# New tables of turns between the two slots of a seven-layer mixed network on one core

### Which function is being tuned?

```python
def step(h, inp):
    dAt, dBxt, ct = inp
    h = dAt * h + dBxt
    return (h, jnp.einsum('bdn,bn->bd', h, ct))
...
x = x + mamba(norm(x)); x = x + moe0(norm(x)); x = x + linear(norm(x)); x = x + moe0(norm(x))
x = x + retention(norm(x)); x = x + moe1(norm(x)); x = x + latent(norm(x)); x = x + moe1(norm(x))
```

### What was edited?

Only the five strings of `TURNS` are replaced. Their lengths and their counts of 0 and 1 stay (4485 turns of TensorE, 4349 of VectorE, 3216 of ScalarE, 408 of Pool, 737 of SyncE), so every engine issues the same instructions with the same waits, in another interleaving of the two slots. The new strings come from a search over interleavings, with durations of this program's trace and with a rule that a product of VectorE and one of Pool with wide SBUF operands do not overlap. No function differs.

```diff
--- before.py
+++ after.py
@@ -141,123 +141,123 @@
 TURNS = {
     "tensor":
-        "111111011110011100010110110000111111110001000101110000000000011110000001100001111100010101010101010010111110011110000000"
-        "011101000001000000000000000000000001000010000100001000001100111000010000100100000100000100111000001000000101110000100001"
...
+        "111101100111100000111111011000111111111000001011100000111010010010011000010011101000111110000000010111011000101110000011"
+        "110001101000001001000100100000000100001000010000100001000000001010011111000011110000100111010011001011100110101010111000"
...
     "vector":
-        "111101101101101111110110011111110000000000001000010000100000000000010010010000000000000000000000000000111110101101110111"
-        "100001111111111011011011001101100110110011011001100110011001100110011001100110011000000100100100001000011100100000000001"
...
+        "101110011011111101100111111111001000100001000100001000000000000001001100110010011000010000001100100000011001100000011111"
+        "101101101111011111100111101111011111111111111011001100110000000000000000010000100001000010000110000001000010000000000000"
...
     "scalar":
-        "000000000000001010101110110100101110101010000011100000001100000110101010101010100000011110111011111011101010000000000010"
-        "000010000010000010000010000010001110101000010000000001000100000000000000000000000001111111111011111111110011111011111111"
...
+        "000000000000000101101110111000110111010101010010011110010001001110010001000000000011101111000011011111111011010110100100"
+        "010000100000100000100000000000000000010101001011111101110011100000000000000000000000000000000000111111111111111011111110"
...
     "gpsimd":
-        "001100000000000000001111111110101010101010100000000011011111111101011101100011001111011000100111011000000000000000000010"
-        "000000000000000101111111111111011011101111111111111111010011001111011000100111011000000000000000000010000000000000000011"
-        "100111111111111110111111111111001011111100111011111000100111011000000000000000000010000000000000010011011111111111111111"
-        "111111111111111001011100011100110100011100110101",
+        "001100000000010100100100111111111111000000000000000011111011111111111001000011100111011000100111011000000000000000000010"
+        "000000000000000011100111011111111111000111100111111111111111011100011111001011100000000000000000011000000000000000001000"
+        "011100011111110011111111111111111111111111011111100011001111011000000000000000000010000000000000000101111111111111101011"
+        "101111111111111111000111001111110000111100110110",
     "sync":
-        "100000000000000100110000000000000001111111111010011111101100110011001100110010000000000000001011011111111111111111111111"
...
-        "00001111100110101",
+        "100000000000001010100001000110000110000110111111111111111110100111000000000000000000000000001011011111111111111111111111"
...
+        "00001111100111001",
 }
```

More of the change, by code:

```diff
@@ L143 @@
     "tensor":
-        "111111011110011100010110110000111111110001000101110000000000011110000001100001111100010101010101010010111110011110000000"
-        "011101000001000000000000000000000001000010000100001000001100111000010000100100000100000100111000001000000101110000100001"
-        "000001110100000000011111111111101100000111111100110111111111110110000000000000000100001000010000100000001011101100000111"
-        "111111110000010111011100111100100000010011000000000000011111100111011101111110010100000000101101100010010001001000001000"
@@ L148 @@
[L148 to L179, removed]
@@ new lines @@
+        "111101100111100000111111011000111111111000001011100000111010010010011000010011101000111110000000010111011000101110000011"
+        "110001101000001001000100100000000100001000010000100001000000001010011111000011110000100111010011001011100110101010111000"
+        "000000000000000000000000000000100111111111111011000001111110001101111000000001000011100000000000010000100000001111001111"
+        "111000001111111111111111111111111000001101000000000000000000000000000000111110010100000000100110001001000100000000000000"
@@ new lines @@
+        "101100100101101111101101111111111011011111100111101101000000010010001001111000000000000000011111011000101011001111111010"
+        "000000111111111111111100000100000001100001001001101001001001001001001001110111110010101001010101010110101001101010100011"
+        "010100101000000101000000001101011011111010000111111111111111100000110111011100110110010011000001011111001100000000000000"
+        "111111111110011110110110011011010111011011011011000100000110101001110101010100101011001010101110100101101011111101011111"
@@ new lines @@
+        "111001010010000010111100000000000000011111010101011000000010001100111111111010011001000111011000111111110010111011011011"
+        "011101101110110111011011101101101101011101000001100001111110010010110011001101111100011100101101010100011101101000111010"
+        "101010100110000000000000000000100000110111000001100000111100000000111001100001001000100100000000100001000010000100000000"
+        "000000011100000011000011111110001110000000000000000000000000000000011100100000111110000010010000000000000000000000000000"
@@ new lines @@
+        "010001000010101001001000101101000100001010101000101011001110000100111011101101111111010111111111111111100011000000000101"
+        "110001011100010010000010000010001101010110101100111111111111111110110000001101111111111111100000000001001100101111110000"
+        "000000000000000111011111111101111111111111111001111110100000000101000001011100010000000000000000000011111011010111110100"
+        "001111111111111111110000101110000001100101001101001001010010100101010100101001110111110010101000110101010110010001001000"
@@ new lines @@
+        "110101000100000101000000100010101011111111011111111110111111111101111101110011000000000100111111010000000000000000001111"
+        "101100101101011100111111111111101110101110010001110110001111111100101101110111010111101101110101111011011101011001111100"
+        "000000111110001111111111111111111111111111111111111100010101101101110110111011011101101110110111011011110110000110000011"
+        "110100101000111010000000000000000000000000000000011001111111011000111010001101011101000111010101010001100000000000000000"
@@ new lines @@
+        "000000000000000010011111110000001011100011110000000000000000000010000000000000001110010000011111100000100100000000000010"
+        "010011011100100011010000001110010100100101010101010100101001001010010011101000100111000011010111100001011101011111110101"
+        "111111111111111111100110000000001001110010111001010010111000111111100011111111111111111111111111111111111000000011111100"
+        "100011100011100011111111101111001111011111111111111111000001001101001000000000000000000000000011111011111100111010110011"
@@ new lines @@
+        "010101010110101100101010100011010010000000110101001101010101100101011101111101001001111111111111111110000010110011001110"
+        "010101010101011101111101111101111101111101111101110011000000101111100110000000111110110110110110110110110011011011011011"
+        "001101101100010000011010101110110110101011101101110101011111111010111111111001010100000101111000000000000000011111001010"
+        "110001100110000011001111111111010010000011011100101111111110010110110110111010111101101110110111011011101101110101100000"
@@ new lines @@
+        "011011100011111111111111000111010101110101101111001111001101100010100000010001111101010010001110000000011101010010000100"
+        "001000010000100001010011101000100001001111110000111100000000000000011000011001101000010000101010010101001001110011111000"
+        "001011100111111110111111101111111111111111111111111000100000100000000000000001000010000100101011101100000111111111110000"
+        "010111110110011110011110111100101110011110011111001100000000101100000111011100100000000000000111011111011110111101111011"
@@ new lines @@
+        "110111101111001101000000101000010111000100000111110010110101010101010110001010110001010110001010110010101011001010100001"
+        "100101011111111101100100001011111111111111111100000100101001110010010100001010000111001111111111111111111111100110010100"
+        "110111110111011000000000101101111010000000000000000000011111110111011011010110110101101101111110110111100011001111111111"
+        "111111111100000101010101010111001001011100101011100101100011111000000000011111001011010101011010110101101011001011010110"
@@ new lines @@
+        "101010110101001000001101010011101101101101110011011101101111101110111111100111001001001000010000010000000011101101101111"
+        "101111101111101111101111101111101110110000000",
+    "vector":
+        "101110011011111101100111111111001000100001000100001000000000000001001100110010011000010000001100100000011001100000011111"
+        "101101101111011111100111101111011111111111111011001100110000000000000000010000100001000010000110000001000010000000000000"
```

(80 more changed lines are left out.)

62 lines of the change are left out of this document (removed).

### What does the profiler show before the change?

One profiled execution on the slowest core, in us unless ns is written; L12 is line 12 of the kernel. 1 busy time (PEld: TensorE's weight loads), 2 busy tenths in 40 slices (PEclk: granted clock), 3 DMA queues, 4 the chain that ended last, 5 costly groups with the idle time before them and its releaser, 6 DMA issues.

```text
span 5536.1 us, 59724 instructions
## 1 busy us (share of the span) xinstructions
PE 4198.8 (76%) x22316; PEld 2100.7 (38%) x22316; DVE 3915.4 (71%) x7151; ACT 2348.7 (42%) x3087; POOL 953.2 (17%) x413
## 2 busy tenths in 40 slices
PE   4578787878777777787779577968778678669769
PEld 2124434334243343442425243524334235416316
DVE  6998866365789986546687997675577898864563
ACT  3334242433665424254375342524547353244344
POOL 2632000000333300000052330000024530000000
PEclk8878887778898877898889787979889888879789
DMA  3311111111221111101121220121112210201100
GB/s 137 107 62 32 39 22 34 20 27 22 69 65 62 59 35 22 39 19 23 28 89 33 68 76 18 22 40 22 29 51 75 75 62 5 56 19 22 40 19 5
DMA packets 129585, 241.90 MB, mean 44 GB/s; under 512 B 16657, under 2 KB 52497, under 8 KB 122769
## 3 DMA queue, kind: packets, MB, share of 16 engines
q1 hardware_dynamic: 129296, 238.09, 16.3%
HBM read 208.53 MB, written 29.49 MB: 43 GB/s over the span
## 4 chain that ended last, share of the span: by engine, by line
PE 30%; DVE 23%; ACT 7%; issue 4%; DMA 3%; POOL 1%; SPq 1%; DVEq 0%; POOLq 0%; ACTq 0%
DVE arena L1555 6%; PE bank L1800 5%; PE bank L1790 5%; ACT arena L1688 4%; PE bank L1637 3%; DVE arena L825 2%; PE bank L1611 2%; DVE bank L817 2%; PE bank L1061 2%; PE bank L1051 2%; PE bank L788 1%; DMA parts<-arena 1%; PE bank L1537 1%; DMA arena<-parts 1%; DVE small L501 1%
## 5 line engine op out<-in xcount | busy, mean ns | idle before, releaser
L834 POOL TENSOR_TENSOR arena<-arena 128x1024 f32<-128x1024 f32 x256 | 767.3, 2999 | 900.2 <-DVE arena L825 899.3
L1555 DVE TENSOR_REDUCE arena<-bank 128x2 f32<-128x1024 f32 (+3 forms) x768 | 788.1, 1083 | 164.2 <-PE bank L1543 110.1
L1688 ACT ACTIVATE arena<-bank 128x1024 f32<-128x1024 f32 (+3 forms) x768 | 693.4, 919 | 448.0 <-PE bank L1611 303.1
L523 POOL TENSOR_TENSOR small<-small,mhalf 128x4 f32<-128x4 f32 x120 | 127.6, 1063 | 3636.0 <-DVE small L506 3635.9
L788 PE MATMUL bank<-arena,consts 128*128 128x512 f32 x1024 | 571.9, 692 | 204.7 <-POOL arena L834 204.7
L825 DVE TENSOR_TENSOR_SCAN arena<-arena,bank 128x1024 f32<-128x1024 f32 x256 | 583.8, 2283 | 22.7 <-PE bank L788 13.2
L1537 PE MATMUL bank<-arena 48*128 48x512 bf16 (+3 forms) x1536 | 335.8, 454 | 290.3 <-DVE arena L1555 261.5
L1811 ACT ACTIVATE arena<-bank,weights 128x512 f32<-128x512 f32 x512 | 348.3, 687 | 472.5 <-PE bank L1790 463.4
L1790 PE MATMUL bank<-arena,weights 128*128 128x512 f32 x1024 | 516.1, 624 | 18.8 <-ACT arena L1811 18.7
L1800 PEld LDWEIGHTS bank<-weights,arena 128*128 128x128 f32 x4096 | 476.2, 192 | 63.4 <-issue 63.0
L1800 PE MATMUL bank<-weights,arena 128*128 128x128 f32 x4096 | 483.3, 276 | 9.2 <-DVE arena L1824 9.1
(11 more groups left out here) (277 smaller groups left out, 5593.1 us busy)
## 6 DMA issues: line engine op xcount, KB each, us to landing
arena<-rows_dram SPq DMA_DIRECT2D x512, 256.0 KB, 3.2
parts<-arena SPq DMA_DIRECT2D x128, 192.0 KB, 4.2
arena<-parts SPq DMA_DIRECT2D x128, 192.0 KB
arena<-parts SPq DMA_DIRECT2D x128, 128.0 KB
arena<-in_tables SPq DMA_DIRECT2D x32, 256.0 KB, 2.8
arena<-parts SPq DMA_DIRECT2D x128, 64.0 KB
weights<-in_wts SPq DMA_DIRECT2D x1, 7644.0 KB, 27.8
X<-in_x SPq DMA_DIRECT2D x8, 256.0 KB, 2.8
```

What stands on the lines that cost most here:

```text
L834: g.tensor_tensor(BX(s, n), BX(s, n), CB(s, n).unsqueeze(1).to_broadcast([P, 2, T]), ALU.mult).then_inc(c.raises("state_c"), 1)
L1555: v.tensor_reduce(minus_max(s)[:, qt, 2 * a2:2 * a2 + 2], both_banks(s, k, n), AXX, ALU.max, negate=True).then_inc(c.drains(2 * k + 1), 1)
L1688: a.activation(quad_probs(s, kt, two, n), both_banks(s, 0, n), ACT.Exp, scale=SCORE_SCALE).then_inc(c.drains(1), 1)
```

### How long did it take before?

| | |
|---|---|
| time, median of 3 | 5549.18 us (5547.69 to 5550.0) |
| the profiled execution | 5537.84 us, span 5536.1 us |
| granted TensorE clock, mean | 0.841 |
| TensorE busy | 4198.8 us (76%) |
| VectorE busy | 3915.4 us (71%) |
| ScalarE busy | 2348.7 us (42%) |
| Pool busy | 953.2 us (17%) |

### What was expected?

VectorE was taken to bound the kernel in the Mamba stretches. From 5549 us, about 30 us for fewer L817 stalls and 5 us for the remaining reordering were subtracted, giving 5514 us, range 5445 to 5575.

### Did it help?

Run time stayed within half a per cent, down by 0.4%.

The kernel with the new strings takes 5528.34 us (median of 16 runs, 5518.02 to 5545.4), the one before 5548.83 us (16 runs beside them): a ratio of 0.996, 95% interval 0.995 to 0.997, or 20 us faster. The prediction said 5514 us.

What follows compares the result with a forecast made beforehand.

Steps and rivals of the forecast that it cites:

- The mechanism: Mamba stretches: L817 issued after Pool's L834 begins takes 2.96 us, not 1.23; such stalls total 83 us of VectorE time.
- The stalls taken away: Mamba products: starting L817 ahead of Pool's product could take away perhaps 60 of the 83 us of VectorE stalls.
- The share on the path: About half of the removed L817 stalls lie on the path, between a 28% lower bound and nearly full VectorE: about 30 us.
- Pool's waiting: Pool's products in Mamba: about 166 us of stalls, costing little because Pool mostly idles for the scan.
- The rest of the reordering: Attention and experts, where TensorE and VectorE alternate on the chain: a gain of about 5 us, with a wide spread.
- strongest case for the other side: Outside Mamba, drifting waits idle TensorE or VectorE some 60 us more than stalls save: 5575 us; chance of slower 0.25.
- the same instructions: Whole kernel: the change moves no work; each engine issues the same instructions, so only idle time and mutual hold-ups can change.

### Why was the prediction right in its direction, and how its sum missed?

**The main cause.** The new tables make the kernel faster because VectorE's product L817 waits for Pool's product L834 less often. Of its 256 instances, 48 took over 1.5 us instead of 1.23 before and 19 do now, 46 us less in all (396.8 to 350.8). With L817 reading its first operand from PSUM instead of SBUF, so that it no longer waits for Pool (and the result is no longer the reference's), the old tables took 5450 us and the new ones 5487 us. The ratio of new to old tables is thus 0.996 with the collisions and 1.0068 without: fewer collisions of this product are worth a factor of 0.989, some 59 us, and the rest of the new interleaving costs 37 us. The 20 us measured are what is left. The single profiled executions put the two at 36 and 26 us. They also show where: until slot 0 has ended its third sequence the new order leads by 41 us with the collisions (4026 against 4067) and by 4 without (3977 against 3981), with 38 us less of L817's stalls in that part; behind it, it loses 31 us with them and 30 without. Pool's own waiting can't be the gain, since it grew: L834 has a mean of 3048 ns after, 2999 ns before.

**The mechanism, right.** The prediction read from two pairs of instructions that the engine that starts second waits for the first to end, inside its own instruction, and that the stalls of L817 add up to 83 us. With one operand of L817 in PSUM all its 256 products took 1.23 us and Pool's 2.39. The scan L825, with one operand in SBUF and one in PSUM, took 2.28 us in every kernel, collisions or not. The Trainium skill, "SBUF — State Buffer", section "Who interferes with whom", states this as a lock: VectorE's second input comes through the read port that it shares with GpSimd, and an instruction with at most one SBUF input, outside the 2-port perf modes, does not contend. The traces agree: L817 has a mean of 1553 ns with two SBUF inputs and 1228 ns with one. One input is not enough by itself, though: L727, a TENSOR_SCALAR with a single input in SBUF, began at 125.95 us in the kernel after, while Pool's product ran until 128.23, and took 2.84 us instead of 0.69.

**The stalls taken away, too high.** 60 of the 83 us were to go; L817 lost 46. Other instructions of VectorE got new collisions (L602 rose from 52.8 to 60.9 us), so its busy time fell by 33 us.

**The share on the path, too low.** The prediction valued a stall at half its length, between the 28% of the chain and a full engine. The 28% set 110 us on the chain against all 397 us of L817; but the chain of the kernel before starts only at 1800.54 us, and of the 219 us that L817 is busy from there on, 110 are half. Taken away altogether, 83 us of VectorE's stalls, with Pool's, gave 92 us. Until slot 0 ends its first sequence, 34 us of stalls gave 47 us (1367 to 1320); from there to the end of its third, 36 gave 39 (2700 to 2661); behind that, 12 us gave 2 (1469 to 1467). So a stall was worth about its whole length where most of them are. That value holds Pool's waiting too, which had been put down as costing little, and a granted clock that rose from 0.838 to 0.846; how large a part each is was not measured by itself.

**The rest of the reordering, wrong in sign.** It was given a gain of 5 us; it cost 37. This is the step that failed, and the predicted 5514 us lies near the measured 5528 by luck: this error and the undervalued stalls go against each other. The rest holds other collisions as well: with L817's waits gone from both orders, L602, L727, L733 and L856 of VectorE are still busy 17 us more in the new one (122 against 105.5). Most of the loss is in one place. New tables until slot 0 has ended its third sequence and old ones from there took 5497 us, 45 us less than the old tables throughout beside it (5542) and some 24 us less than the new ones; the reverse took 5573 us, 31 us more than the old ones. That last stretch takes 1500 us in the new order and 1469 in the old. The prediction's strongest case for the other side, an interleaving that idles TensorE or VectorE outside Mamba by 60 us more than it saves, pointed this way; its size was too large, and its cause, waits that drift from the searched order, was not tested.

**What is known of the last stretch.** Why it takes 31 us more is open. What differs first is the meeting of the slots. Slot 0 runs ahead: its first expert layer ends 366 us into the stretch (486 in the old order), opposite slot 1's recurrence, which ends its first direction at 400 us (360 in the old). Exp for the one and Gelu for the other then alternate on ScalarE. The timeline of ScalarE in the kernel after, in slot 1's recurrence:

```profile
4324.23 1.28 ACT L803 ACT_TABLE_LOAD   x1
4325.52 1.33 ACT L803 ACTIVATE arena<-arena,weights 128x511 f32<-128x511 f32 x2
4326.87 1.28 ACT L1078 ACT_TABLE_LOAD   x1
4328.17 0.81 ACT L1078 ACTIVATE arena<-arena,weights 128x512 f32<-128x512 f32 x1
4329.00 1.28 ACT L803 ACT_TABLE_LOAD   x1
```

In the old order the first direction of the same recurrence has ScalarE to itself, one pair of Exp every 3.59 us (the second direction meets Gelu there too):

```profile
4363.29 1.33 ACT L803 ACTIVATE arena<-arena,weights 128x511 f32<-128x511 f32 x2 [2.26 <-DVE arena L825]
4366.88 1.33 ACT L803 ACTIVATE arena<-arena,weights 128x511 f32<-128x511 f32 x2 [2.25 <-DVE arena L825]
4370.47 1.33 ACT L803 ACTIVATE arena<-arena,weights 128x511 f32<-128x511 f32 x2 [2.25 <-DVE arena L825]
```

With Gelu and Ln turned into Tanh, so that no table is switched, the last stretch fell from 1500 to 1478 us in the new order and from 1469 to 1466 in the old, which leaves 12 of the 31 us. The Trainium skill, "ScalarE: Activation LUTs", section "Table sets: the hidden batching unit", says that Exp and Tanh lie in one set and Gelu in another; the traces agree, with 246 loads before and a single one after the edit.

Yet the switches shown above do not explain those 19 us. Slot 1's recurrence stays as late without them (391 against 349 us into the stretch), and up to the end of the last Gelu of that kind of expert layer, 716 us into the stretch in the new order and 681 in the old, both orders gain about the same, 10 and 12 us. The 19 us arise behind that point, where the new order became 12 us faster (784 to 772) while its granted clock rose from 0.81 to 0.83, and the old one 9 us slower (788 to 797) while its clock fell from 0.85 to 0.83. The kernel with the old order there and all its loads took 798 us, at 0.83. So a part of the 19 us goes with TensorE's clock. The same holds for the 31: in the three traces with the new order and its loads this stretch takes 1497 to 1504 us at a clock of 0.83, in the other five 1466 to 1479 us at 0.84 or 0.85, and the same 6148 matmuls are busy 1157 to 1161 us in the former and 1130 to 1143 in the latter. Whether the order lowers the clock, and how, no run tells.

**What the table loads are not.** The prediction took every engine to issue the same instructions, but ScalarE's table loads depend on the order. They fell from 246 to 214 over the whole kernel, 41 us of ScalarE time, which looks like an explanation of a 20 us lead. With no switches left the lead is 22 us (5523 to 5501), so over the whole kernel they are not its cause. Until slot 0 has ended its third sequence, where the new order saves 58 of them, it leads by 41 us with the loads and by 32 without; those 9 us lie within the 10 us by which a stretch of the same order varied.

### What carries over to other kernels?

Look at the spread of one instruction's duration before its mean: 1.23 us in most cases and up to 3.39 in some is a wait hidden in busy time, and here, where VectorE is nearly full, it cost about its whole length. The start order decides who pays, so let the fuller engine's product go first, or give it an operand in PSUM. That was worth 92 us here against 20 us from new tables, in a kernel that read whatever lay in PSUM; bringing the real operand there was not tried and may cost a part of it. Forbid all pairs that collide and not one alone: the new tables spared L817 and hit L602.

A reordering moves every stage: cut it at states that both orders pass through and price each stretch. Here the best of both took 5497 us against 5542 for the old tables beside it. Before a few us of one stretch are put down to a cause, compare two executions of the same order, and the granted clock: the same last stretch took 1469 us at 0.85 and 1479 at 0.84. Price a switch of ScalarE's table by what its removal gives, here 25 us for 245 of them, 0.1 us each, and not by its 1.28 us.

### What did the runs show of the hardware that was not expected?

- Taking away L817's collisions gave more than VectorE's stalls: 92 us for 83 us. Pool's product shortened too, from 3.00 to 2.39 us, and the mean granted clock rose from 0.838 to 0.846.
- A table load took 1.28 us and little beside it: one that began at 4324.23 was followed by the ACTIVATE at 4325.52. Yet 245 of them fewer, 314 us, gave 25 us.
- Instructions shorter than the recurrence's products collide too: L602, 0.69 us for 512 columns, took up to 2.72 us in the kernel after. So does L727, with one SBUF input: 0.69 us, and 2.84 beside Pool's product.
- A stretch with the same order and the same state at its start takes nearly the same time in different kernels: 1469 and 1479 us for the old last stretch, 1500 and 1504 us for the new one. The 10 us of the first pair go with the clock: 0.85 and 0.84, and TensorE busy 1130 and 1143 us for the same matmuls.
